# Letting the first two node batches of a message-passing kernel wait for a computed count of stored edge groups

### What is the reference?

```python
dst = jnp.minimum((12500 * jax.random.uniform(k, (200000,)) ** 2.0).astype(jnp.int32), 99999)
_o = jnp.argsort(dst, stable=True); src = src[_o]; dst = dst[_o]

agg = jax.ops.segment_sum(x[src], dst, num_segments=N_NODES)        # convolutions 0 to 2
agg = jax.ops.segment_sum(xproj[etype, src], dst, num_segments=N)   # convolution 3
msg = msg + basis[:, None] * xk[src, idx]                           # convolutions 4 and 5: four of these,
agg = jax.ops.segment_max(msg, dst, num_segments=N)                 # then a maximum
...
h = jax.nn.relu(_graph_conv(x, ...))      # dense work on each node follows each aggregate:
x = _layernorm(x + out, axis=-1)          # products, bias, residual, normalisation
```

### What was edited?

At the end of the edge stage of c = 0 VectorE works out, from the row number of the last node of batch 0 and of batch 1, how many groups must be stored in each of the two buffers before the rows of that batch are complete, and writes four integers (`stores_needed`). GpSimd loads them into registers after the node gathers of c = 0. For c > 0 the gathers of batches 0 and 1 wait for those counts in place of the full counts, and in the convolutions with a sum also until the last edge group of their buffer was turned, since `agg` lies in `plain_rows`; the full counts are waited for ahead of the third batch. ScalarE copies the row numbers of these two batches for c > 0 before the edge stage and not after it.

```diff
+        in_half = sb("in_half", [P, 3], F32)
+        last_f = sb("last_f", [P, 2], F32)
+        last_i = sb("last_i", [P, 2], I32)
+        cut_i = sb("cut_i", [P, 2], I32)
+        stores_needed = sb("stores_needed", [P, 2, 2], I32)
...
+        s_needed = sem("stores_needed")
...
@@ gpsimd
-                for k in range(2):
-                    pool.wait_ge(s_stored[k], 16 * GP * (c + 1))
+                if c == 0:
+                    for k in range(2):
+                        pool.wait_ge(s_stored[k], 16 * GP)

                 def gather_batch(i, k):
                     m = node_use(c, i)
+                    if c > 0 and i == 0:
+                        if MODE[c] == SUM:
+                            pool.wait_ge(s_turned[k], edge_use(c, GP))
+                        for l in range(2):
+                            pool.wait_ge(s_stored[l], needed[l][k] + 16 * GP * c)
+                    if c > 0 and (i, k) == (1, 0):
+                        for l in range(2):
+                            pool.wait_ge(s_stored[l], 16 * GP * (c + 1))
                     pool.wait_ge(s_end[k], m + 1)
                     wait_for(pool, s_pre[k], m)
...
+                if c == 0:
+                    pool.wait_ge(s_needed, 1)
+                    needed = [[pool.value_load(stores_needed[P - 1:P, l, b:b + 1], min_val=16, max_val=16 * GP)
+                               for b in range(2)] for l in range(2)]
@@ scalar
+                if c > 0:
+                    for k in range(2):
+                        stage_rows(c, 0, k)
+                    for k in range(2):
+                        stage_ends(0, k)
+                pairs(act, edge_step, c, GP, SETUP_PAIRS if c == 1 else 0)
+                take_back(GP - 1, 1)
...
-                for k in range(2):
-                    stage_ends(0, k)
+                if c == 0:
+                    for k in range(2):
+                        stage_ends(0, k)
@@ vector, c == 0
                     find(V.tensor_copy(end_row[:, :], cum[:, :]))
+                    last = cum[:, BT - 1:2 * BT:BT]
+                    find(V.memset(in_half[:, 0:1], 0.0))
+                    find(V.tensor_scalar(in_half[:, 1:3], last, float(HALF), None, ALU.is_ge))
+                    find(V.scalar_tensor_tensor(out=last_f[:, :], in0=in_half[:, 1:3], scalar=float(-HALF), in1=last,
+                                                op0=ALU.mult, op1=ALU.add))
+                    find(V.tensor_copy(last_i[:, :], last_f[:, :]))
+                    find(V.tensor_scalar(last_i[:, :], last_i[:, :], 9, None, ALU.logical_shift_right))
+                    find(V.tensor_tensor(last_f[:, :], in_half[:, 1:3], in_half[:, 0:2], ALU.subtract))
+                    find(V.tensor_scalar(cut_i[:, :], last_f[:, :], float(GROUPS - 1), None, ALU.mult))
+                    find(V.tensor_tensor(last_i[:, :], last_i[:, :], cut_i[:, :], ALU.max))
+                    for k in range(2):
+                        find(V.tensor_scalar(cut_i[:, :], last_i[:, :], 2 - k, None, ALU.add))
+                        find(V.tensor_scalar(cut_i[:, :], cut_i[:, :], 1, None, ALU.logical_shift_right))
+                        find(V.tensor_scalar(cut_i[:, :], cut_i[:, :], 4, None, ALU.logical_shift_left))
+                        find(V.tensor_scalar(stores_needed[:, k, :], cut_i[:, :], 16, None, ALU.max))
+                    dve.sem_inc(s_needed, 1)
                     find(V.tensor_scalar(nonempty[:, :], cnt[:, :], 0.0, None, ALU.is_gt))
```

More of the change, by code:

```diff
@@ L654, in edge_step @@
                         take_back(*before(i, k))
-                if c > 0:
-                    for k in range(2):
-                        stage_rows(c, 0, k)
-                pairs(act, edge_step, c, GP, SETUP_PAIRS if c == 1 else 0)
-                take_back(GP - 1, 1)
                 def stage_ends(i, k):
```

### Where does the old version spend its time?

One profiled execution on the slowest core, in us unless ns is written; L12 is line 12 of the kernel. 1 busy time (PEld: TensorE's weight loads), 2 busy tenths in 40 slices (PEclk: granted clock), 3 DMA queues, 4 the chain that ended last, 5 costly groups with the idle time before them and its releaser, 6 DMA issues. The chain is left out here.

```text
span 13476.1 us, 113519 instructions
## 1 busy us (share of the span) xinstructions
PE 4987.0 (37%) x28365; PEld 4357.8 (32%) x28365; DVE 3537.0 (26%) x4329; ACT 1592.4 (12%) x3647; POOL 9590.5 (71%) x9976
## 2 busy tenths in 40 slices
PE   2222223111113111113611111475555567555555
PEld 2222222111112111112411111365555556555554
DVE  3333332111113111111411111233333332333334
ACT  0000001000001000001400000240000033000001
POOL 6777777777777777776377777657777765777776
PEclk5555555555555555555755555687777888787876
DMA  3222222222222222222422222377777767777774
GB/s 84 65 66 65 65 65 53 65 66 65 65 65 56 65 65 66 65 65 53 175 65 65 65 65 65 133 266 213 214 211 214 213 224 262 213 213 212 215 212 132
DMA packets 1033857, 1639.01 MB, mean 122 GB/s; under 512 B 274097, under 2 KB 736595, under 8 KB 1033715
## 3 DMA queue, kind: packets, MB, share of 16 engines
q0 software_dynamic: 418944, 941.80, 28.1%
q1 hardware_dynamic: 611553, 692.60, 14.9%
q10 hardware_dynamic: 3218, 3.20, 0.1%
HBM read 1106.06 MB, written 530.65 MB: 121 GB/s over the span
## 5 line engine op out<-in xcount | busy, mean ns | idle before, releaser
L443 POOL DMA_INDIRECT arena<-knot_table,idx_now x3126 | 3071.6, 983 | 1178.0 <-issue 1085.0
L1152 DVE TENSOR_TENSOR_SCAN scanned<-keep,scanned,PS 128x512 f32<-128x512 bf16 x1170 | 1492.6, 1276 | 6468.9 <-PE PS L819 6433.1
L819 PE MATMUL PS<-ident,plain_rows 128*128 128x128 f32 x3136 | 852.3, 427 | 6276.5 <-DMA plain_rows<-x_table,idx_now 1608.3
L825 PE MATMUL PS<-ident,arena 128*128 128x128 f32 x12544 | 2119.0, 348 | 1825.1 <-DVE arena L1135 1825.1
L819 PEld LDWEIGHTS PS<-ident,plain_rows 128*128 128x128 f32 x3136 | 561.3, 217 | 6566.0 <-issue 6565.9
L825 PEld LDWEIGHTS PS<-ident,arena 128*128 128x128 f32 x12544 | 2055.7, 261 | 1888.6 <-issue 1888.6
L443 POOL DMA_INDIRECT plain_rows<-rel_table,idx_now x1563 | 1479.0, 946 | 690.5 <-issue 637.2
L443 POOL DMA_INDIRECT plain_rows<-h_table,idx_now x1563 | 1495.4, 957 | 511.3 <-issue 443.4
L443 POOL DMA_INDIRECT plain_rows<-in_x_dram,idx_now x1563 | 1482.1, 948 | 523.0 <-issue 442.5
L443 POOL DMA_INDIRECT plain_rows<-x_table,idx_now x1563 | 1477.4, 945 | 515.5 <-issue 443.5
L1135 DVE TENSOR_TENSOR arena<-arena,basis 128x512 f32<-128x512 f32 x1568 | 994.0, 695 | 2683.2 <-DMA arena<-knot_table,idx_now 2683.2
(11 more groups left out here) (139 smaller groups left out, 2181.7 us busy)
## 6 DMA issues: line engine op xcount, KB each, us to landing
scanned_rows<-turned_rows SPq DMA_DIRECT2D x1176, 256.0 KB
knot_table<-arena SPq DMA_DIRECT2D x196, 800.0 KB, 3.6
keep<-keep_sum SPq DMA_DIRECT2D x1568, 64.0 KB
rel_table<-arena SPq DMA_DIRECT2D x98, 512.0 KB, 3.6
keep<-keep_max SPq DMA_DIRECT2D x784, 64.0 KB
arena<-knot_table,idx_now POOLq DMA_INDIRECT x3126
plain_rows<-in_x_dram,idx_now POOLq DMA_INDIRECT x1563
plain_rows<-h_table,idx_now POOLq DMA_INDIRECT x1563
```

Of the source, the lines that this page charges most:

```text
L443: pool.indirect_dma_start(into[:, t * width:(t + 1) * width], None, tables[c], bass.IndirectOffsetOnAxis(ap=idx_now[:, k, h, j:j + 1].bitc ...
L819: last = nc.tensor.transpose(turn_ps[k][:, j * P:(j + 1) * P], v[:, j, :], ident[:, :])
L825: last = nc.tensor.matmul(turn_ps[k][:, j * P:(j + 1) * P], v[:, j, s, :], ident[:, :], start=(s == 0), stop=(s == CORNERS - 1))
L1152: V.tensor_tensor_scan(scanned[:, k, :], keep[:, k, :], turn_ps[k], init, *ops).then_inc(s_scanned[k], 1)
```

### What were the times without the change?

| what | value |
|---|---|
| time, median of three runs | 13484.65 us (13481.9 to 13489.39) |
| the profiled execution: its own time, its span | 13477.77 us, 13476.1 us |
| POOL busy | 9590.5 us, 71% of the span |
| PE, DVE, ACT busy | 4987.0, 3537.0, 1592.4 us |
| gathers of node rows (L460) | 588, busy 583.5 us, 448.3 us of idle time before them |

### What did the forecast say?

Bound by a drain in which GpSimd idles after the last edge gather until the last group is stored. Gains of 46 us less about 4 us of added steps gave about 42 us: 13443 us, between 13426 and 13464.

### What happened to the run time?

Run time stayed within half a per cent, down by 0.34%.

The kernel with the change takes 13441.98 us (median of seven runs, 13433.51 to 13445.89) against 13484.65 us before. The ratio is 0.9966, 95% interval 0.9956 to 0.9976: faster by 0.34% (the two medians alone give 0.9968). The profiled execution shows a span of 13431.8 us, 44.3 us less than before.

The account below looks back on a forecast made before the run.

Parts of the forecast that it names:

- The rows of the first two batches are stored long before, so their 14 issues fill the drain: After the last edge gather: counts for both batches are met long before, and 14 issues of 0.95 plus 0.30 us take 17.5 us.
- VectorE then waits for the carry row: Node-stage start, convolution 1: carry row issued at 4158.51, landing by 4161; VectorE starts about 8 us earlier.
- Convolutions 1 and 5 are paced by the stream of gathers, 9 and 13 us.: Node stages 1 and 5: GpSimd's node gathers set the pace, gaining 9 and 13 us; convolution 5's third batch still waits.
- Convolutions 2, 3 and 4 follow VectorE's start, 8 us each.: Node stages 2, 3 and 4: other chains run behind VectorE's start, so each gains 8 us.
- 16 steps on VectorE cost about 4 us in convolution 0.: Ahead of convolution 0's first node gather: 16 small VectorE steps at up to 0.35 us each cost about 4 us.
- The strongest way to no gain: Products and table stores pace convolutions 2 to 4; only VectorE's 8 us each in 1 and 5 arrives: 12 us, 13473 us.

### Why the prediction came out at the measured time, and where one step failed

The prediction was 13443 us with a gain of 42 us; the measured median is 13441.98 us, 42.7 us less than before. The main cause is the one that it named. Before, GpSimd stood idle from the last edge gather until the last group was stored, 10.23 us in convolution 1 and 16.94 us in convolution 5; now it starts on the 14 gathers of the first two node batches in that time, the first of them 1.25 us behind the last edge gather. With the row numbers staged ahead but the full counts waited for, the idle time came back (9.64 and 16.09 us) and the ratio to the kernel before was 0.9999 (0.9989 to 1.0009). So the early wait makes the gain, and the staging alone makes none.

- *The rows of the first two batches are stored long before, so their 14 issues fill the drain, the time from the last edge gather until the last group is stored.* Right. In convolution 1 the first issue was forecast 1.25 us behind the last edge gather and the rows of batch 0 usable at 11.2 us; measured were 1.25 us and, by the copy that their landing released, 11.23 us.
- *VectorE then waits for the carry row (one row that is loaded when all groups are stored) and starts about 8 us earlier.* Right in kind; measured 7.5 us in convolution 1 (21.1 to 13.6 us behind the last edge gather), with 7.40 us of waiting that the carry load ended. That load took 3.0 us from its issue to VectorE's start, where the forecast had 2.5.
- *Convolutions 1 and 5 are paced by the stream of gathers, 9 and 13 us.* Right; measured 10.0 and 12.4 us for the stage from a convolution's last edge gather to the first one of the next. In convolution 1 the first node gather moved by 9.9 us, and all 98 then ran 0.30 us apart in both kernels, busy for 102.2 and 102.1 us. In convolution 5 it moved by 16.6 us, of which 3.2 went to the wait of the third batch for VectorE's fix of the first, as forecast, and 1.0 to gathers that took longer. The size for convolution 1 is not firm: on the other chip the stage took 156.8 us with the full waits kept and 149.9 with constant counts, 6.9 us less, because the gathers, 9.3 us earlier, were busy for 100.7 us and not 98.1.
- *Convolutions 2, 3 and 4 follow VectorE's start, 8 us each.* The size was near (8.1, 9.4 and 9.0 us), but the reason failed for convolution 3. With the change VectorE started 7.4 us earlier there, the third batch's first gather came 9.9 us earlier, and the stage gained 9.4. With a second buffer for the carry row VectorE started 2.05 us earlier again than with the change, the third batch stood at 18.73 us for 18.87, and the stage took 291.3 us for 292.2. With only the first batch early the third batch came 1.0 us later than with constant counts, VectorE started 0.25 us earlier, and the stage took 293.2 us for 291.9. So this stage moved with the gathers and not with VectorE's start; what ties it to them is not shown. In convolution 4, where the two moved by different amounts, the stage's change lies between them. With the change VectorE started 6.6 us earlier and the third batch came 11.9 us earlier, held back by 4.22 us of waiting for VectorE's fix of batch 0; with the second buffer that wait closed, and the stage fell to 285.4 us, from 290.8 with the change. Which of the two sets it is not shown. For convolution 2 the runs scatter too much to say.
- *16 steps on VectorE cost about 4 us in convolution 0.* The steps took 0.20 us each, not up to 0.35, and moved the first node gather by 3.3 us; but the stage grew by 5.4 us. Some 1.4 us of the rest lie in the gathers, which were busy for 95.6 us and not 94.2, and which took 93.8 and 94.6 us in two other kernels with the same steps. The other 0.7 us lie between VectorE's last rows of that stage and the first edge gather of the next convolution: 3.5 us in the three kernels without computed counts, and 4.2 to 4.7 us in the three with them. This part comes with the computation, the sum left it out, and why it arises stays open. With constants in place of the computation the stage took 149.7 us, and 154.1 and 155.1 us in two kernels with it on the same chip, so the computation is the cause of 4 to 5.5 us.

Convolutions 1, 3 and 4 gained 3.4 us more than forecast, convolution 5 gained 0.6 us less and convolution 0 lost 1.4 us more, so the errors partly cancel. That the sum came within 1 us of the median is luck; its terms were off by up to 1.4 us, and the stages they are compared with scatter by more than that.

The strongest way to no gain was that products and table stores of convolutions 2 to 4 swallow the earlier start. They did not: these three stages gave 26.6 us of the 49.0 us gained in convolutions 1 to 5.

The busy time of 0.94 us per gather is the issue alone: the seventh gather of batch 0 ended at 4164.28 us in the trace, and the copy that waits for its rows ran at 4165.82, 1.5 us later. The Trainium skill's page Perfetto Trace Analysis (section DMA Instruction — SWDGE (GPSIMD)) says the same, that the profiler's end of such a transfer is when its descriptors have been written, not when the data have moved; the trace agrees with it.

### What carries over to other kernels?

Where one engine issues both the last transfers of a stage and the first of the next, look at its idle time between them: here 10 to 17 us at each of five boundaries, because the next stage waited for everything, and its first parts needed only data that were stored long before. How much to move ahead is read from that gap: seven issues of 1.25 us filled the short drains to within 1.5 us but left 8.84 us of the 17 us one, which the second batch took: without it that stage lost about 4 us. A wait for a partial count is safe only where the count names the right transfers: the Trainium skill's page DMA: Bandwidth & Descriptors (section Why a DMA increments its semaphore by 16 and not by 1) warns that with two transfers in flight on one semaphore a count can be reached before the earlier one has landed; in this kernel a buffer's next store is issued only once its last one was counted, and no run here shows the other case.

### What did the runs show of the hardware that was not expected?

A wait of GpSimd on a register's value showed no price beside one on a constant: in both kernels the first early gather stood 1.25 us behind the last edge gather. The same program took 13484.65 us on one chip and 13462.26 us on another, and there the kernel that keeps the full waits has node stages 1, 2 and 5 that are some 5 us shorter than in the kernel before here, half of what the change is worth in convolution 1. In convolutions 1 and 5 most of that lies in single gathers that keep GpSimd busy for up to 1.4 us where most take 0.94: the 98 gathers of convolution 1 were busy for 102.2 and 102.1 us in the two kernels on the first chip and for 98.1 to 100.7 us in the four on the second, those of convolution 5 for 101.4 and 102.4 against 96.6 to 98.8 us. What makes a gather take longer is not shown. A difference of a few microseconds between two stages is read more safely with the busy time of their gathers beside it.
